# A fused AdaLN block with mixture of experts: routing stage, closing sums and causal mask set up differently

## The diff under test

The mask `above` and its bfloat16 copies are loaded and cast by GpSimd in the first stage instead of at the start of attention. In the routing stage x is loaded through ScalarE's DMA queue; the second norm is split so that ScalarE forms (x - mean) * root and VectorE multiplies and adds over a whole batch at once; the one-hot tables of slot tiles have two parts instead of three, in four groups of 16, with the tile numbers widened by ScalarE and the product with the place made by VectorE from a widened table, and GpSimd has no part in them. NS, the number of slot tiles, falls from 72 to 71 (the tables are NSP = 72 wide). The routing weights are computed by VectorE in between the first 12 expert tiles instead of after the last one. In the closing sums the result rows are read per batch, and ScalarE also scales the second choice of two of the four tiles of a batch, so that VectorE sums these two in one instruction. The diff, cut to its core:

```diff
--- before.py
+++ after.py
@@ -25,7 +25,7 @@
 G, HG = 4, 4
 E, FF = 8, 512
 FB = FF // 128
-NS = 2 * NT + E
+NS, NSP = 2 * NT + E - 1, 2 * NT + E
...
-            pool.wait_ge(set_in, 32)
+            pool.wait_ge(set_in, 48)
             pool.wait_ge(zeroed, 1)
             nc.gpsimd.tensor_scalar(keep["k_pack"][:].rearrange("p a n -> p (a n)"),
                                     keep["k_pack"][:].rearrange("p a n -> p (a n)"), one_rows[:], None, ALU.add)\
                 .then_inc(packs_set, 1)
+            nc.gpsimd.memset(keep["above"][:, 0:L - 128], 0.0)
+            nc.gpsimd.tensor_copy(keep["above_bf"][:], keep["above"][:, L - 128:L])
+            pool.wait_ge(w_in, 48)
+            nc.gpsimd.tensor_copy(keep["ident_bf"][:], ident[:])
...
         @block.sync
         def _(sp):
-            sp.dma_start(above[:, L - 128:L], io["above"]).then_inc(const_in, 16)
-
...
-            nc.vector.tensor_copy(ident_bf[:], ident[:]).then_inc(const_cast, 1)
-            nc.vector.memset(above[:, 0:L - 128], 0.0).then_inc(const_cast, 1)
-            dve.wait_ge(const_in, 16)
-            nc.vector.tensor_copy(above_bf[:], above[:, L - 128:L]).then_inc(const_cast, 1)
-            dve.wait_ge(const_cast, 3)
...
         def _(pe):
-            pe.wait_ge(const_cast, 3)
...
         var, root, half = sb("var", [128, NT]), sb("root", [128, NT]), sb("half", [128, NT])
+        shift = sb("shift", [128, NT])
         norm, hT = sb("norm", [128, 2, TB, D]), sb("hT", [128, 2, L])
...
@@ -751,7 +750,12 @@
             return [io["w2_T"][half_of, :, fb, :].rearrange("e p c -> p e c") for fb in (2 * kind - 4, 2 * kind - 3)]
 
 
-        hot = [a[:].bitcast(BF16)[:, 0:NT * 3 * NS].rearrange("p (t s n) -> p t s n", s=3, n=NS) for a in (pv, recip)]
+        GROUP = 16
+        HOT, WIDE = 2 * NSP * GROUP, NT * 2 * NSP
+        bf = lambda a, start, n: a[:].bitcast(BF16)[:, start:start + n]
+        place_wide = bf(pv, 0, WIDE).rearrange("p (t n) -> p t n", n=NSP)
+        hot = [bf(a, start, HOT).rearrange("p (t s n) -> p t s n", s=2, t=GROUP)
+               for a, start in ((pv, WIDE), (recip, 0), (recip, HOT), (recip, 2 * HOT))]
 
 
...
@@ -778,12 +779,9 @@
                 load_pv(b)
                 load_recip(b)
                 if b == 0:
-                    load_x(0)
                     for par in range(2):
                         sp.wait_ge(keep["sums_out"][par], 16 * (NB * G // 2))
                     sp.dma_start(den[late, :], heads[late, DK, :]).then_inc(den_in, 16)
-                if b == 2:
-                    load_x(1)
             for b in range(EARLY, NB):
...
+            for i in range(2):
+                tiles = slice(NT // 2 * i, NT // 2 * (i + 1))
+                act.dma_start(x1[:, tiles, :], io["x"][:, tiles, :]).then_inc(x_in[i], 16)
...
+            def normalize(b):
+                act.wait_ge(shift_done, b // 4 + 1)
+                if b >= 2:
+                    act.wait_ge(scaled, b - 1)
+                for t in range(TB):
+                    at = TB * b + t
+                    last = nc.scalar.activation(norm[:, b % 2, t, :], x1[:, at, :], ACT.Identity,
+                                                bias=shift[:, at:at + 1], scale=root[:, at:at + 1])
+                last.then_inc(norm_done, 1)
...
+            normalize(0)
+            normalize(1)
             for b in range(NB):
                 if b == 2:
                     square_root(1)
+                if b + 2 < NB:
+                    normalize(b + 2)
                 copy_hT(b)
                 if b:
...
-            for k in range(2):
-                act.wait_ge(hot_done, k + 1)
-                nc.scalar.activation(hot[k][:, :, 1, :], hot[k][:, :, 2, :], ACT.Copy, scale=partition).then_inc(by_part_done, 1)
+
+            def widen(i):
+                nc.scalar.activation(hot[i][:, :, 0, :], tile_bf[:, GROUP * i:GROUP * (i + 1), None].broadcast_to([128, GROUP, NSP]),
+                                     ACT.Copy).then_inc(tile_wide_done, 1)
+
+            def by_part(i):
+                act.wait_ge(hot_done, i + 1)
+                nc.scalar.activation(hot[i][:, :, 1, :], hot[i][:, :, 0, :], ACT.Copy, scale=partition).then_inc(by_part_done, 1)
+
+            act.wait_ge(h_out, 16 * NB)
+            act.wait_ge(slots_done, 1)
+            widen(0)
+            widen(1)
+            by_part(0)
+            widen(2)
+            by_part(1)
+            widen(3)
+            by_part(2)
+            by_part(3)
             for i in range(2):
                 act.wait_ge(diff_done, i + 1)
...
                 add_bias(b)
-            for k in range(2):
-                pool.wait_ge(hot_done, k + 1)
-                nc.gpsimd.tensor_tensor(hot[k][:, :, 0, :], hot[k][:, :, 2, :],
-                                        number_bf[:, NT * k:NT * (k + 1), None].broadcast_to([128, NT, NS]),
-                                        ALU.mult).then_inc(by_place_done, 1)
-
         @block.tensor
         def _(pe):
 
...
-                pe.wait_ge(by_part_done, i // 2 + 1)
-                pe.wait_ge(by_place_done, i // 2 + 1)
                 pe.wait_ge(lanes_done, i + 1)
-                for j in range(16):
-                    a = 16 * i + j
-                    last = nc.tensor.matmul(inv_ps[:, 0:3 * NS], lanes[i][:, :, j], hot[a // NT][:, a % NT, :, :].rearrange("p s n -> p (s n)"),
-                                            start=i == 0 and j == 0, stop=i == 3 and j == 15)
+                pe.wait_ge(by_part_done, i + 1)
+                pe.wait_ge(by_place_done, i + 1)
+                for j in range(GROUP):
+                    last = nc.tensor.matmul(inv_ps[:, 0:2 * NSP], lanes[i][:, :, j], hot[i][:, j, :, :].rearrange("p s n -> p (s n)"),
+                                            start=i == 0 and j == 0, stop=i == 3 and j == GROUP - 1)
             last.then_inc(inv_done, 1)
 
         @block.vector
...
+                nc.vector.scalar_tensor_tensor(shift[:, half_of], mean_var[:, half_of, 0], -1.0, root[:, half_of],
+                                               ALU.mult, ALU.mult).then_inc(shift_done, 1)
 
             def second_norm(b):
 
-                for t in range(TB):
-                    at = TB * b + t
-                    last = nc.vector.scalar_tensor_tensor(norm[:, b % 2, t, :], x1[:, at, :], mean_var[:, at, 0:1],
-                                                          parts[:, P_CB, b, :], ALU.subtract, ALU.mult)
-                step(last)
-                for t in range(TB):
-                    at = TB * b + t
-                    last = nc.vector.scalar_tensor_tensor(h[:, at, :], norm[:, b % 2, t, :], root[:, at:at + 1],
-                                                          parts[:, P_SB, b, :], ALU.mult, ALU.add)
-                last.then_inc(h_done, 1)
+                tiles = slice(TB * b, TB * (b + 1))
+                across = lambda part: parts[:, part, b:b + 1, :].broadcast_to([128, TB, D])
+                dve.wait_ge(norm_done, b + 1)
+                nc.vector.tensor_tensor(h[:, tiles, :], norm[:, b % 2, :, :], across(P_CB), ALU.mult).then_inc(scaled, 1)
+                dve.wait_ge(scaled, b + 1)
+                nc.vector.tensor_tensor(h[:, tiles, :], h[:, tiles, :], across(P_SB), ALU.add).then_inc(h_done, 1)
...
             dve.wait_ge(parts_done, 4)
+            residual(5)
             second_norm(0)
-            residual(5)
+            residual(6)
             second_norm(1)
-            residual(6)
-            second_norm(2)
             residual(7)
             variance(1)
+            second_norm(2)
+            inverse_root(1)
             second_norm(3)
-            inverse_root(1)
             for b in range(4, NB):
                 second_norm(b)
...
             step(ts(pos_int[:], pos_int[:], 127, None, ALU.bitwise_and))
-            nc.vector.tensor_copy(tile_bf[:], tile_int[:])
+            nc.vector.tensor_copy(tile_bf[:], tile_int[:]).then_inc(slots_done, 1)
             step(nc.vector.tensor_copy(lane_bf[:], pos_int[:]))
             
             def lane_one_hot(i):
                 nc.vector.tensor_tensor(lanes[i], number_wide, lane_bf[:, None, 16 * i:16 * i + 16].broadcast_to([128, 128, 16]),
                                         ALU.is_equal).then_inc(lanes_done, 1)
 
-            def tile_one_hot(k):
-                nc.vector.tensor_tensor(hot[k][:, :, 2, :], number_bf[:, None, 0:NS].broadcast_to([128, NT, NS]),
-                                        tile_bf[:, NT * k:NT * (k + 1), None].broadcast_to([128, NT, NS]),
-                                        ALU.is_equal).then_inc(hot_done, 1)
-
-            tile_one_hot(0)
-            dve.wait_ge(h_out, 16 * NB)
-            tile_one_hot(1)
-            dve.wait_ge(wide_done, 1)
-            lane_one_hot(0)
-            lane_one_hot(1)
-            lane_one_hot(2)
-            lane_one_hot(3)
+            def tile_one_hot(i):
+                dve.wait_ge(tile_wide_done, i + 1)
```

(159 more changed lines are left out.)

2 lines of the change are left out of this document (removed).

## The program it belongs to

```python
h = _layernorm(x) * (1 + ca) + sa                 # first norm, per batch sa, ca
q, k, v = split(h @ W_qkv + b_qkv)
scores = where(causal, q @ k.T / sqrt(8), -inf)
x = x + ga * (softmax(scores) @ v @ W_out + b_out)
h = _layernorm(x) * (1 + cb) + sb                 # second norm, per batch sb, cb
logits = h @ gate_w.T                             # 4096 tokens x 8 experts
# phi_routing: m, sel = top_k(logits, 2); for k in 0, 1:
#   mask = (m[k] - logits) / max(|logits|, m[k]) > 0.02 (and the first choice, for k = 1)
#   weight[k] = softmax(where(mask, -inf, logits))[sel[k]]
out = sum over e of wte[:, e] * (silu(h @ w1[e].T) * (h @ w3[e].T)) @ w2[e].T
x = x + gb * out
```

## Baseline

| quantity | before |
|---|---|
| median of 3 runs | 721.25 us (719.62 to 721.69) |
| the profiled execution | 721.05 us, span 719.3 us |
| mean granted TensorE clock | 0.897 of full speed |
| busy share PE, DVE, ACT, POOL | 81%, 72%, 59%, 52% |
| routing stage, first to last instruction | 354.2 to 465.8 us |
| expert tiles, PE | 469.8 to 684.2 us, one tile each 2.87 us in the chain of waits |
| VectorE in one expert tile, four instructions | 1.95 us (0.69 + 0.69 + 0.29 + 0.28) |
| VectorE, one pass of 128x256 float32 | 0.43 us |
| the two quarters of result rows first at ScalarE | 693.4 and 697.0 us (1 MB each) |
| after the last expert tile | 684.8 to 719.3 us |

### One profiled run, no edit

One profiled execution on the slowest core, in us unless ns is written; L12 is line 12 of the kernel. 1 busy time (PEld: TensorE's weight loads), 2 busy tenths in 40 slices (PEclk: granted clock), 3 DMA queues, 4 the chain that ended last, 5 costly groups with the idle time before them and its releaser, 6 DMA issues. The chain is left out here.

```text
span 719.3 us, 15740 instructions
## 1 busy us (share of the span) xinstructions
PE 585.8 (81%) x4104; PEld 411.9 (57%) x4105; DVE 520.4 (72%) x1552; ACT 424.9 (59%) x765; POOL 373.4 (52%) x580
## 2 busy tenths in 40 slices
PE   3778999999999999998665650489999999999900
PEld 2443555555555555554364550368888888888800
DVE  5967877888788888886058999846666666666597
ACT  2562888888888888887420543145555555555532
POOL 5120566666666666655336003356666666666325
PEclk9995999999999999999975555779999999999965
DMA  5100122222222222222397710011111111112185
GB/s 154 29 5 23 53 77 79 82 82 79 82 79 78 78 78 78 78 77 86 111 277 234 239 45 0 0 39 48 47 48 44 44 46 45 44 48 45 31 209 149
DMA packets 52935, 56.99 MB, mean 79 GB/s; under 512 B 8480, under 2 KB 34592, under 8 KB 52896
## 3 DMA queue, kind: packets, MB, share of 16 engines
q1 hardware_dynamic: 47216, 45.96, 22.6%
q0 software_dynamic: 4672, 9.45, 4.8%
q10 hardware_dynamic: 1008, 1.11, 0.6%
HBM read 25.04 MB, written 17.56 MB: 59 GB/s over the span
## 5 line engine op out<-in xcount | busy, mean ns | idle before, releaser
L448 DVE CUSTOM_DVE_ANT_0 b_unused<-b_max_ps,b_above 128x512 f32<-128x512 f32 (+2 forms) x384 | 186.0, 512 | 55.3 <-PE b_max_ps L482 50.1
L646 POOL TENSOR_SCALAR_AFFINE_SELECT b_probs<-b_probs 128x256 f32<-128x256 f32 (+1 forms) x320 | 109.3, 361 | 128.1 <-ACT b_probs L596 93.6
L596 ACT ACTIVATE b_probs<-b_ab_ps 128x1024 f32<-128x1024 f32 x128 | 131.1, 1027 | 24.9 <-PE b_ab_ps L510 22.6
L482 PE MATMUL b_max_ps<-k_bf,q_own 128*128 (+4 forms) x512 | 132.9, 316 | 8.6 <-DVE b_above_bf L455 4.4
L1230 POOL DMA_INDIRECT y_rows<-d_y,dst x72 | 70.9, 984 | 55.4 <-DVE d_y L1397 55.4
L510 PE MATMUL b_ab_ps<-q_pack,b_k_own 128*128 128x512 f32 (+2 forms) x384 | 97.0, 361 | 0.6 <-ACT b_probs L596 0.6
L540 PE MATMUL b_o_ps<-b_probs,v_aug 128*32 128x512 f32 (+3 forms) x1024 | 95.7, 448 | 1.2 <-POOL b_probs L646 1.1
L482 PEld LDWEIGHTS b_max_ps<-k_bf,q_own 128*128 128x128 bf16 x512 | 42.7, 99 | 86.7 <-DVE b_row_max L448 71.2
L1383 DVE TENSOR_TENSOR d_g<-d_silu,d_ps 128x512 f32<-128x512 f32 x72 | 49.5, 688 | 54.5 <-ACT d_silu L1331 33.7
L1224 POOL DMA_INDIRECT d_h<-h_rows,src x72 | 69.7, 968 | 34.9 <-issue 21.5
L510 PEld LDWEIGHTS b_ab_ps<-q_pack,b_k_own 128*128 128x128 f32 x384 | 69.2, 194 | 13.4 <-issue 2.2
(11 more groups left out here) (201 smaller groups left out, 1121.4 us busy)
## 6 DMA issues: line engine op xcount, KB each, us to landing
sums<-out_T SPq DMA_DIRECT2D x32, 256.0 KB, 2.0
k_pack<-k_hi SPq DMA_DIRECT2D x64, 64.0 KB, 2.0
q_pack<-q_hi SPq DMA_DIRECT2D x64, 64.0 KB
w_lo<-in_w_T SPq DMA_DIRECT2D x4, 1024.0 KB, 8.7
d_y_both<-y_rows SPq DMA_DIRECT2D x8, 512.0 KB, 7.2
a_x<-in_x SPq DMA_DIRECT2D x4, 512.0 KB, 7.9
q_own<-q_bf SPq DMA_DIRECT2D x128, 8.0 KB
k_pack<-k_lo SPq DMA_DIRECT2D x32, 64.0 KB, 1.9
```

The lines of the kernel that those rows point to most:

```text
L448: last = nc.vector.tensor_tensor_reduce(unused[:, at, c:c + n], max_ps[at][:, c:c + n], above[:, L - n:L], 1.0, -LOWEST, ALU.add, ALU.max, ...
L482: last = nc.tensor.matmul(bank[:, c:c + 128 * (i + 1)], q_own[:, gv, j, i * 128:(i + 1) * 128], k_bf[:, bass.ds(bv * L, 128 * (i + 1))], s ...
L596: nc.scalar.activation(probs[:, g % 2, j // 2, 1024 * (j % 2):1024 * (j % 2 + 1)], ab_ps[:, 1024 * (j % 2):1024 * (j % 2 + 1)], ACT.Exp, s ...
L646: nc.gpsimd.affine_select(out=p, in_=p, pattern=pattern, compare_op=ALU.is_ge, fill=0.0, base=0, channel_multiplier=-1).then_inc(masked, 1)
```

## Expected

VectorE was taken to pace most stretches touched, TensorE the expert tiles. Terms 2.8 + 6 + 6 + 2.9 - 1 + 5 = 21.7 us saved, taken as 21, gave 700 us, range 693 to 709.

## On the chip

Run time went down by 2.4%.

The changed kernel takes 703.22 us (median of 4 runs, 702.28 to 704.01), beside 720.84 us for the kernel before; the ratio is 0.9755, with a 95% interval of 0.9731 to 0.9778. That is 17.6 us less, where 21 us less was forecast (700 us, range 693 to 709).

What follows compares the result with a forecast made beforehand.

Steps and rivals of the forecast that it cites:

- the mask: Start of the attention stage: TensorE no longer waits for the cast of the mask, about 2.8 us saved.
- the expert tile: Expert stage: one expert tile less, 2.87 us saved, entered in the sum as 2.9.
- the tables: Routing stage: without GpSimd all four lane tables take 1.21 us; tables take some 11 us instead of 17, 6 saved.
- the second norm: Routing stage: cheaper VectorE passes save 0.9 us a batch, 7.3 in all; ScalarE may pace part, so 6 counted.
- the closing sums: After the experts: VectorE takes 2.1 us a batch instead of 2.66, first data about 1.5 us earlier; together 5 us.
- the routing weights: Between the first twelve expert tiles, where VectorE has about 0.9 us free in each: a cost of 1 us charged.
- the feared low clock: Expert tiles: TensorE granted the lower clock; with stalls from inserted weights over 22 us lost, to 724 us; slower 0.03.

## Looking back

### Why the prediction was right, and which of its terms were off

The kernel takes 703.2 us instead of 720.8, where 700 us was forecast from five terms. The direction of the total, the terms of the mask and of the expert tile, and the largest term, the tables, held. Two terms, the second norm and the closing sums, are half of what was forecast or less, each because a wait was left out or taken too small. That the total came out 4 us short of the sum of 21.7, and not about 6, is luck: the tables gave 0.6 us more than forecast, and a cost of 1 us that was charged for the routing weights did not appear.

**The main cause of the gain, its largest single part, is that GpSimd has no part any more in the one-hot tables.** A VectorE pass with two inputs in SBUF and a GpSimd product take turns when they meet. Before, two lane tables of 2048 elements took 5.06 us each beside GpSimd's products of 6.28 and 5.02 us, and 1.21 us without them. With the change all four take 1.22 us, and the stretch from the logits to the first expert gather fell from 40.0 to 33.4 us. With the products alone given back to GpSimd (four of 1152 elements) it took 38.6 us, and the kernel 707.7 us: 5.2 of the 6.6 us are lost again by that. The forecast had 6 us. The second of the two lane tables in the timeline of before, beside GpSimd's second product:

```profile
450.18 5.02 POOL L882 TENSOR_TENSOR c_recip<-c_recip,c_number_bf 128x2304 bf16<-128x2304 bf16 x1
...
451.22 5.06 DVE L1100 TENSOR_TENSOR c_wout_ga<-c_attn,c_lane_bf 128x2048 bf16<-128x2048 bf16 x1
```

The other 1.4 us (two-part tables, widened tile numbers) were not tried apart. The Trainium skill, "SBUF — State Buffer", section "SBUF: two separate sides", states this as a rule: the port pair that the two engines share is "an exclusive lock, not a bandwidth split", held by the one that starts first, also by VectorE passes with two SBUF inputs beside a GpSimd pass that reads SBUF. The traces agree beside GpSimd's products, with passes of 0.42 us that last 2.58; beside a GpSimd pass with one tensor input they do not, as the last section shows.

**The closing sums** were to give 5 us and give 2.5. The step that failed took VectorE's own passes, 2.1 us a batch instead of 2.66, as the pace, as if GpSimd's product by the gate were free beside them. The same turns are taken here: the sum of half a batch takes 0.42 us alone and 1.48 us beside GpSimd, so that GpSimd's 1.65 us lie in the chain and a batch takes 2.53 us. With that product moved to VectorE, a batch took 2.19 us though VectorE had 0.7 us more to do, and the closing part 30.3 us instead of 31.7. The other half of the term held: the first sum starts 8.1 us behind the issue of the last scatter instead of 9.9, 1.8 us earlier, where 1.5 was forecast. The clue stood in the trace of before: four passes took 2.14 us beside GpSimd, and the first four, from 695.00 us on, were over when GpSimd began at 696.23, after 1.2 us. It was read as their price and carried into the sum. The rule that explained the tables in the same forecast was not applied here.

**The routing weights** were charged 1 us between the expert tiles, and cost nothing that shows: 214.9 us for the tiles, against 215.1 with the weights behind them. With the weights put back behind the last tile of the changed kernel the closing part is 3.9 us longer, and the kernel takes 707.0 us. That is not what the move gave: in the changed kernel ScalarE waits for both weights, where before it waited for the first only, and the first sum then starts 12.2 us behind the last scatter, later than the 9.9 of the kernel before. The move by itself, in the kernel before, was not run; by the traces it gave no more than the earlier start of 1.8 us. Expert tiles and one tile less gave 3.2 us where 1.9 (2.9 less 1) was forecast; a period of 2.87 us is seen in both traces, and the 0.3 us above it are within what this stretch varies by. A kernel with 72 tiles and all else changed was not run.

**The second norm** was to give 6 us and gave 2.7. The step that failed was that nearly all of VectorE's saved time (7.3 us, of which ScalarE was to hold back 1.3) would reach the logits. ScalarE held back more. Four states of this stretch (start of the routing stage to the first pass over the logits) are known:

| | old order of batches | new order |
|---|---|---|
| norm by VectorE alone | 72.9 us (the kernel before) | 74.3 us |
| norm split with ScalarE | 72.8 us | 70.2 us (with the change) |

Neither part gains alone: the split gives nothing in the old order (VectorE stands for 1.78 and 1.71 us until ScalarE has normalized), the new order costs 1.4 us without the split, and together they give 2.7. Where this code was left alone the stretch took 70.0 to 70.9 us, so the differences of 2 us and more are clear. The kernel before also loads x through another queue; what that does was not tried. Why it is not 6 is read from the traces, not shown by a run. In the norm loop (33 us) ScalarE is busy 27.3 us instead of 16.5; TensorE waits 4.5 us for VectorE's normed rows instead of 8.5, but 3.3 us for ScalarE's copies instead of 1.1, up to 2.0 us at once. It is busy 23.8 us there, at the lower of its clocks (granted 0.50), before and after alike (22.1 us, 0.55).

**The mask** was to give 2.8 us. With it put back the kernel took 705.6 us, 2.1 us more by the ratios and 2.4 by the medians, and its routing stage starts 1.9 us later, so it is worth about 2.

**Not slower**: the feared low clock in the expert stage did not come; the tiles keep their 2.87 us. The terms as measured are 2 + 2.7 + 6.6 + 3.2 + 2.5 = 17.0 us, beside 17.6 timed; that they agree to better than 1 us is more than stretches read from single profiles can promise. The spans of the two profiles differ by 18.4 us, since that of before has a few microseconds at the lower TensorE clock in the attention stage, worth 1.6 us, which no other profile shows.

### What to carry to other kernels

When work is shared between VectorE and GpSimd, add their times where a VectorE pass that reads two SBUF operands meets a GpSimd product of two tensors, and look in the trace for short passes that end soon after a GpSimd pass; a VectorE pass more can be faster than a GpSimd pass beside it. When half of a step moves to another engine, give the first engine something to do during the hand-over, or nothing may be gained, as in the old order here. Small chains that nobody needs until the end can be free between the tiles of a loop paced by TensorE, if the engine has room in each tile: here 0.9 us of 2.87.

### What the runs showed of the hardware

Not all VectorE instructions wait for GpSimd. In this part of the timeline of after, the statistics and their aggregation (one SBUF input) run at their usual length while GpSimd is busy (381.75 to 383.01), while two-input products of 16 elements, of which a like one takes 0.17 us alone (387.96), last 1.17 and 1.19 us, and so does a one-input scalar operation:

```profile
381.64 0.87 DVE L1017 BATCH_NORM_STATS2 c_stats<-x 128x6 f32<-128x128 f32 x4
381.75 1.26 POOL L899 TENSOR_TENSOR c_attn<-c_pv,c_recip 128x512 f32<-128x512 f32 x1 [0.94 <-DMA c_recip<-recips]
...
382.55 0.38 DVE L1021 BATCH_NORM_AGGREGATE c_mean_var<-c_stats 128x2 f32<-128x6 f32 x4
...
382.97 1.27 POOL L904 TENSOR_TENSOR x<-x,c_ga_bias 128x512 f32<-128x512 f32 x1
383.10 1.17 DVE L54 TENSOR_TENSOR c_half<-c_root 128x16 f32<-128x16 f32 x1
...
384.19 1.27 POOL L899 TENSOR_TENSOR c_attn<-c_pv,c_recip 128x512 f32<-128x512 f32 x1
384.30 1.19 DVE L55 TENSOR_TENSOR c_half<-c_half,c_var 128x16 f32<-128x16 f32 x1
...
385.52 1.19 DVE L56 TENSOR_SCALAR c_half<-c_half 128x16 f32<-128x16 f32 x1
...
387.96 0.17 DVE L1033 SCALAR_TENSOR_TENSOR c_shift<-c_mean_var,c_root 128x16 f32<-128x16 f32 x1
```

What GpSimd does matters too. In the first stage of after, two-input products of VectorE keep their 0.17 us in the middle of a GpSimd pass with one tensor input (9.69 to 12.55 us), while a one-input scalar operation, 0.17 us alone, lasts 0.96 us, to the end of GpSimd's next instruction. The profile of before shows the same (0.17, 0.17 and then 0.24 us, to 12.05, where GpSimd's pass ends at 12.03), and so do the others in which the two meet:

```profile
9.69 2.86 POOL L128 TENSOR_SCALAR k_pack<-k_pack,a_one_rows 128x1024 f32<-128x1024 f32 x1 [0.20 <-POOL k_pack L125]
...
11.58 0.17 DVE L54 TENSOR_TENSOR a_half<-a_root 128x8 f32<-128x8 f32 x1
11.78 0.17 DVE L55 TENSOR_TENSOR a_half<-a_half,a_var 128x8 f32<-128x8 f32 x1
11.98 0.96 DVE L56 TENSOR_SCALAR a_half<-a_half 128x8 f32<-128x8 f32 x1
12.50 0.41 POOL L131 MEMSET above<- 128x384 f32 x1
```

So the turns are not one rule for all pairs: which instructions wait for each other has to be read from the trace.

GpSimd is slowed as well: its pass by the gate takes 1.26 us in the first closing batch and 1.65 us in the later ones, where it begins while VectorE's residual pass still runs.
